# One transformer layer in fp32 on one core: the down product in six blocks and 17 matmuls, scale and variance operations moved from VectorE to ScalarE, the values product ahead of the transposes of x

### What is the reference?

```python
def fp4_quant_dequant(x):                      # blocks of 16 along the last axis
    scale = max(max(abs(xb)) / 6.0, 1e-12)     # of each block
    q = _GRID[searchsorted(_MID, abs(xb / scale))] * sign(xb) * scale

def fp4_linear(x, w):
    return einsum('bsk,nk->bsn', fp4_quant_dequant(x), fp4_quant_dequant(w))

# attention, per batch
q, k, v = (y @ Wq + bq) / 16, y @ Wk + bk, y @ Wv + bv
w = softmax(where(causal, q @ k.T, -inf))
x = layernorm(y + (w @ v) @ Wo + bo)
# FFN
h = silu(fp4_linear(x, w_gate)) * fp4_linear(x, w_up)
out = layernorm(x + fp4_linear(h, w_down))
```

### What was edited?

- Down product: the inner width of 704 is cut into five blocks of 128 rows and one of 64, instead of twice (128, 128, 96 padded to 128). The first five take three matmuls each. The last takes two: its hi part (64 rows) is copied by two DMAs of each step into both halves of hT_x, against a wd_hi whose last block has the weights' hi in rows 0 to 63 and their lo in rows 64 to 127; the second matmul is lo by hi with 64 rows. The transposes of h fill four blocks of psA and two of psB.
- VectorE gives away two small operations of each step: xscale (the scale of x times rstd) and the addition of eps to the variances are now ScalarE activations, the sign going into the weights' scales. The two halves of gate times up, of the block maxima of h and (on ScalarE) of the silu become one operation each over 704 columns; with one group of scores, the row maximum is one reduction instead of two. The max operation of x's rounding moves behind those of hT_lo.
- Order: gate and up lie in banks 0, 1 and 2, 3; both gate halves are computed ahead of both up halves. The values product, and what ScalarE and VectorE do behind it, comes ahead of the transposes of x. ScalarE copies hT_hi earlier in steps with one group of scores.

```diff
-KD = 3
-HPAD = KD * P
+KD = -(-INNER // P)
+ODD = INNER - (KD - 1) * P
...
+        hq = sb("hq", [P, 2, KD * P])
+        hT_hi, hT_lo = sb("hT_hi", [P, KD * P], F32R), sb("hT_lo", [P, KD * P], F32R)
+        hT_x = sb("hT_x", [P, P], F32R)
...
         def gate_bank(a):
-            return score_bank(2 * a)
+            return score_bank(a)
         def up_bank(a):
-            return score_bank(2 * a + 1)
+            return score_bank(2 + a)
+        def both_halves(which):
+            return psS[:, :].rearrange("p (w a n) -> p w a n", a=2, w=2)[:, which, :, 0:HALF]
+        def in_halves(row):
+            return row.rearrange("p (a n) -> p a n", a=2)
+        def h_bank(a):
+            return (psA[:, :], slice(0, ROWS)) if a == 0 else (psB[:, 0:KD * P - ROWS], slice(ROWS, KD * P))
...
+            wait(sp, w_lo_set, len(w_banks))
+            sp.dma_start(wd_hi[ODD:P, KD - 1, :].bitcast(F32), wd_lo[0:ODD, KD - 1, :].bitcast(F32)).then_inc(wd_moved, 16)
             for t in range(BATCH * TILES + LAG):
+                if exists(t - 5, BATCH * TILES):
+                    wait(sp, hT_hi_set, 2 * (t - 4))
+                    for half in range(2):
+                        sp.dma_start(hT_x[half * ODD:(half + 1) * ODD, :].bitcast(F32),
+                                     hT_hi[0:ODD, (KD - 1) * P:KD * P].bitcast(F32)).then_inc(hT_moved, 16)
...
-                    wait(pool, x_scale, after_tile(it, t - 2, 4, 4))
+                    wait(pool, xscale_set, after_tile(it, t - 2, more=1))
...
-                    act.activation(hT_hi[:, a, :], ps[:, 0:HPAD], ACT.Copy).then_inc(hT_hi_set, 1)
-                def silu(a):
-                    wait(act, gate_done, after_tile(it, t - 3, 2, a + 1))
-                    wait(act, h_done, after_tile(it, t - 4, 2, a + 1))
-                    act.activation(gate[:, a * HALF:(a + 1) * HALF], gate_bank(a)[:, 0:HALF],
-                                   ACT.Silu).then_inc(silu_done, 1)
+                    bank, cols = h_bank(a)
+                    act.activation(hT_hi[:, cols], bank, ACT.Copy).then_inc(hT_hi_set, 1)
+                def copies_h():
+                    if has(5):
+                        copy_h(0)
+                        copy_h(1)
...
-                if has(3):
-                    wait(act, turned_x, after_tile(it, t - 3, more=1))
-                    act.activation(xT_hi[:, :], x_bank[:, 0:H], ACT.Copy).then_inc(xT_hi_set, 1)
...
+                if has(3):
+                    wait(act, turned_x, after_tile(it, t - 3, more=1))
+                    act.activation(xT_hi[:, :], x_bank[:, 0:H], ACT.Copy).then_inc(xT_hi_set, 1)
...
+                early = not has(0) or groups(i) == 1
+                if early:
+                    copies_h()
+                for item in work:
+                    copy_work(it, *item)
                 if has(2):
                     size_of(x_quant, t - 2, xp[:, :].bitcast(F32), xv[:, :], x_abs)
-                for item in work:
-                    copy_work(it, *item)
+                    wait(act, x_scale, after_tile(it, t - 2, 3, 2))
+                    wait(act, rstd_set, t - 1)
+                    wait(act, x_quant, after_tile(it, t - 4, 4, 4))
+                    act.activation(xscale[:, t % 2, :], xsize[:, t % 2, :], ACT.Identity,
+                                   scale=rstd1(t - 2)).then_inc(xscale_set, 1)
...
-                if has(5):
-                    copy_h(0)
-                    copy_h(1)
+                if not early:
+                    copies_h()
                 if has(3):
-                    silu(0)
-                    silu(1)
+                    wait(act, gate_done, after_tile(it, t - 3, more=1))
+                    wait(act, h_done, after_tile(it, t - 4, more=1))
+                    act.activation(in_halves(gate), both_halves(0), ACT.Silu).then_inc(silu_done, 1)
                 if has(1):
                     wait(act, ln1, after_tile(it, t - 1, 4, 4))
                     act.activation(nx1[:, (t - 1) % 6, :], z1[:, :], ACT.Identity, scale=-1.0,
                                    bias=mv1[:, 0:1]).then_inc(nx1_set, 1)
+                if has(1) or has(6):
+                    if has(6):
+                        wait(act, ln2, after_tile(it, t - 6, 3, 3))
+                    wait(act, rstd_set, t - 1)
+                    act.activation(ve[:, :], moments[:, :, 1], ACT.Identity, bias=eps[:, :]).then_inc(var_set, 1)
...
-                def gated(tile, a):
-                    wait(dve, silu_done, after_tile(it, tile, 2, a + 1))
-                    wait(dve, up_done, after_tile(it, tile, 2, a + 1))
-                    wait(dve, h_quant, after_tile(it, tile - 1, 4, 1))
-                    dve.tensor_tensor(h[:, a * HALF:(a + 1) * HALF], gate[:, a * HALF:(a + 1) * HALF],
-                                      up_bank(a)[:, 0:HALF], ALU.mult).then_inc(h_done, 1)
...
+                if has(0):
+                    wait(dve, v_hi_set, after_tile(it, t, more=1))
+                    dve.tensor_tensor(v_lo[:, t % V_SLOTS, :], value_bank[:, 0:H], v_hi[:, t % V_SLOTS, :].bitcast(F32),
+                                      ALU.subtract).then_inc(v_lo_set, 1)
                 if has(3):
                     wait(dve, xT_hi_set, after_tile(it, t - 3, more=1))
                     dve.tensor_tensor(xT_lo[:, :], x_bank[:, 0:H], xT_hi[:, :].bitcast(F32),
                                       ALU.subtract).then_inc(xT_lo_set, 1)
...
-                    for c in range(groups(i)):
-                        wait(dve, scores_done, after_group(it, t, c + 1))
-                        lo, hi = c * ROWS, min((c + 1) * ROWS, (i + 1) * P)
-                        dve.tensor_reduce(chunk_max[:, c:c + 1], psS[:, lo:hi], AX.X, ALU.max).then_inc(max_part, 1)
-                        if c == 0 and groups(i) > 1:
-                            h_magics()
-                    wait(dve, max_part, after_group(it, t, groups(i)))
-                    dve.tensor_reduce(neg_max[:, :], chunk_max[:, 0:groups(i)], AX.X, ALU.max,
-                                      negate=True).then_inc(max_merged, 1)
+                    if groups(i) == 1:
+                        wait(dve, scores_done, after_group(it, t, 1))
+                        dve.tensor_reduce(neg_max[:, :], psS[:, 0:(i + 1) * P], AX.X, ALU.max,
+                                          negate=True).then_inc(max_merged, 1)
...
-                if has(2):
-                    magics(x_magic, x_abs, t - 2, xp[:, :])
...
-                if has(1) or has(6):
-                    if has(1):
-                        wait(dve, ln1, after_tile(it, t - 1, 4, 4))
-                    if has(6):
-                        wait(dve, ln2, after_tile(it, t - 6, 3, 3))
-                    wait(dve, rstd_set, t - 1)
-                    dve.tensor_scalar(ve[:, :], moments[:, :, 1], EPS, None, ALU.add).then_inc(var_set, 1)
+                if has(2):
+                    magics(x_magic, x_abs, t - 2, xp[:, :])
                 if has(3):
-                    gated(t - 3, 0)
-                    gated(t - 3, 1)
-                    h_max(t - 3, 0)
-                    h_max(t - 3, 1)
-                    wait(dve, h_scale, after_tile(it, t - 3, 4, 2))
+                    wait(dve, silu_done, after_tile(it, t - 3, more=1))
+                    wait(dve, h_quant, after_tile(it, t - 4, 4, 1))
+                    wait(dve, up_done, after_tile(it, t - 3, more=1))
+                    dve.tensor_tensor(in_halves(h), in_halves(gate), both_halves(1), ALU.mult).then_inc(h_done, 1)
+                    wait(dve, h_done, after_tile(it, t - 3, more=1))
+                    block_max(h_scale, h, hamax[:, :])
+                    wait(dve, h_scale, after_tile(it, t - 3, 3, 1))
...
-                    wait(dve, rstd_set, t)
-                    wait(dve, x_quant, after_tile(it, t - 3, 4, 4))
-                    dve.tensor_scalar(xscale[:, (t - 1) % 2, :], xsize[:, :], rstd1(t - 1), -1.0 / NUDGE,
-                                      ALU.mult, ALU.mult).then_inc(x_scale, 1)
...
-                if has(3):
-                    wait(pe, x_quant, after_tile(it, t - 3, 4, 4))
-                    wait(pe, h_done, after_tile(it, t - 4, 2, 2))
-                    for k in range(KH):
-                        mm = pe.transpose(x_bank[:, k * P:(k + 1) * P], xq[:, (t - 3) % 2, k * P:(k + 1) * P], ident[:, :])
-                    mm.then_inc(turned_x, 1)
                 if has(0):
                     if has(4):
-                        wait(pe, silu_done, after_tile(it, t - 4, 2, 2))
+                        wait(pe, h_done, after_tile(it, t - 4, more=1))
                     else:
                         wait(pe, v_lo_set, after_tile(it, t - 1, more=1))
                     for k in range(KH):
...
                         mm = three(value_bank[:, 0:V_COLS], yT_hi[:, k, cols], yT_lo[:, k, cols],
                                    wvo_hi[:, k, :], wvo_lo[:, k, :], k == 0, k == KH - 1)
```

(156 more changed lines are left out.)

1 line of the change is left out of this document (removed).

### What does the profiler show before the change?

How to read it: one execution, slowest core, us unless ns; L and a number is a source line. 1 busy time by engine, 2 the same in 40 slices (tenths; PEclk the granted TensorE clock), 3 DMA queues, 4 the chain that set the end, 5 groups by cost and what they waited for, 6 DMA issues and landing times.

```text
span 2173.1 us, 40518 instructions
## 1 busy us (share of the span) xinstructions
PE 2060.7 (95%) x14296; PEld 1935.8 (89%) x14296; DVE 1670.4 (77%) x4153; ACT 1341.8 (62%) x2623; POOL 1331.1 (61%) x1309
## 2 busy tenths in 40 slices
PE   4799999999999999999999999999999999999996
PEld 3699998999889998999989999899988999889986
DVE  7787679877787768876688767987678876887665
ACT  1466567665676566665576656766666665666553
POOL 3476557655676547765577655866467655676545
PEclk7899999999999999999999999999999999999998
DMA  2000000000000000000000000000000000000000
GB/s 79 10 16 18 8 18 21 21 18 16 11 21 18 18 18 21 21 9 18 18 21 18 21 6 19 21 18 18 9 18 21 21 18 17 19 21 11 9 6 17
DMA packets 39178, 39.36 MB, mean 18 GB/s; under 512 B 3521, under 2 KB 38722, under 8 KB 38978
## 3 DMA queue, kind: packets, MB, share of 16 engines
q1 hardware_dynamic: 38978, 36.78, 5.3%
HBM read 19.99 MB, written 16.78 MB: 17 GB/s over the span
## 4 chain that ended last, share of the span: by engine, by line
PE 72%; DVE 17%; issue 5%; POOL 3%; ACT 2%; DMA 0%; SPq 0%; DVEq 0%; POOLq 0%; ACTq 0%
PE psS L875 12%; PE psS L877 12%; PE psS L876 12%; PE psO L875 8%; PE psO L877 7%; PE psO L876 7%; PE psA L1017 2%; PE psB L1017 2%; DVE xscale L864 2%; DVE pT_lo L721 2%; DVE chunk_max L779 2%; PE psA L1043 1%; PE psB L1043 1%; PE psC L875 1%; DVE ffn L735 1%
## 5 line engine op out<-in xcount | busy, mean ns | idle before, releaser
L555 ACT ACTIVATE probs<-psS,exp_bias 128x128 f32<-128x128 f32 (+15 forms) x128 | 149.7, 1169 | 431.5 <-DVE exp_bias L793 431.5
L434 POOL TENSOR_TENSOR ffn<-ffn,hinv 128x704 f32<-128x704 f32 x128 | 178.1, 1391 | 329.8 <-DVE hinv L853 327.3
L460 POOL TENSOR_TENSOR ffn<-ffn 128x704 f32<-128x704 f32 x128 | 217.6, 1700 | 251.4 <-DVE ffn L746 251.4
L875 PE MATMUL psS<-wgu_hi,xT_hi 128*128 128x352 f32 x1024 | 340.2, 332 | 14.0 <-ACT probs L555 12.5
L875 PE MATMUL psO<-v_hi,pT_hi 128*128 128x256 f32 x1088 | 324.5, 298 | 21.4 <-DVE pT_lo L721 21.4
L877 PE MATMUL psS<-wgu_hi,xT_lo 128*128 128x352 f32 x1024 | 329.5, 322 | 0.0
L876 PE MATMUL psS<-wgu_lo,xT_hi 128*128 128x352 f32 x1024 | 329.3, 322 | 0.0
L877 PE MATMUL psO<-v_hi,pT_lo 128*128 128x256 f32 x1088 | 308.0, 283 | 0.0
L876 PE MATMUL psO<-v_lo,pT_hi 128*128 128x256 f32 x1088 | 307.7, 283 | 0.0
L875 PE MATMUL psS<-yT_hi,qT_hi 128*128 128x512 f32 (+3 forms) x640 | 242.3, 379 | 0.0
L875 PE MATMUL psO<-wd_hi,hT_hi 128*128 128x256 f32 x768 | 221.1, 288 | 19.0 <-DVE hT_lo L727 19.0
(11 more groups left out here) (155 smaller groups left out, 6284.4 us busy)
## 6 DMA issues: line engine op xcount, KB each, us to landing
y_in<-in_L_attn_y_all SPq DMA_DIRECT2D x32, 512.0 KB, 3.9
out<-x SPq DMA_DIRECT2D x128, 128.0 KB, 1.7
nx<-in_L_ffn_w_down SPq DMA_DIRECT2D x1, 704.0 KB, 6.9
ffn<-in_L_ffn_w_gate SPq DMA_DIRECT2D x1, 640.0 KB, 5.2
ffn<-in_L_ffn_w_up SPq DMA_DIRECT2D x1, 640.0 KB, 5.7
probs<-in_L_attn_Wq SPq DMA_DIRECT2D x1, 256.0 KB
probs<-in_L_attn_Wk SPq DMA_DIRECT2D x1, 256.0 KB
probs<-in_L_attn_Wv SPq DMA_DIRECT2D x1, 256.0 KB
```

What stands on the lines that cost most here:

```text
L434: pool.tensor_tensor(blocks(out), blocks(src), spread(inv, n), ALU.mult).then_inc(done, 1)
L460: pool.tensor_tensor(hv, hv, hp.bitcast(F32), ALU.add).then_inc(h_quant, 1)
L555: act.activation(probs[:, t % 2, 0:(i + 1) * P], psS[:, 0:(i + 1) * P], ACT.Exp, bias=exp_bias[:, t % 2:t % 2 + 1], accum_out=row_sum[:, t ...
L875: pe.matmul(dst, a_hi, b_hi, start=first, stop=False)
```

### How long did it take before?

| | before |
|---|---|
| time, median of 3 (lowest to highest) | 2175.83 us (2175.64 to 2177.07) |
| the profiled execution's own time | 2174.91 us |
| its span in the profile | 2173.1 us |
| TensorE (PE) busy | 2060.7 us, 95% |
| VectorE (DVE) busy | 1670.4 us, 77% |
| ScalarE (ACT) busy | 1341.8 us, 62% |
| GpSimd (POOL) busy | 1331.1 us, 61% |
| mean granted TensorE clock | 0.988 of full |
| chain that ended last | PE 72%, DVE 17%, issue 5%, POOL 3%, ACT 2% |
| PE idle before the down product, for hT_lo (DVE) | 19.0 us in 39 waits |
| PE idle before the product with V, for pT_lo (DVE) | 21.4 us in 35 waits |
| PE idle before the transposes of x, for late (POOL) | 14.2 us in 24 waits |
| PE idle before the gate product, for probs (ACT) | 12.5 us in 30 waits |
| store of out, from issue to landing (median) | 1.7 us for 128 KB |

### What did the forecast say?

The prediction took TensorE to bound most of the kernel, with gaps only in the short steps. From 2176 us it took 15 us for the matmuls removed and 23 us for gaps filled: 2138 us, range 2116 to 2160.

### Faster or slower?

The edit hardly moved the run time (-0.39%).

| | time, us (runs) | ratio to before, 95% interval |
|---|---|---|
| before, same chip | 2175.86 (6) | |
| after | 2167.57 (6) | 0.9961 (0.9951 to 0.9972) |

The change makes the kernel 8.3 us faster. The forecast was 38 us; the time lies 7.6 us above its range, which ended at 2160 us.

The account below looks back on a forecast made before the run.

Parts of the forecast that it names:

- taking one matmul of 18 away saves 0.117 us a step, 15 us: Down product on TensorE: one matmul fewer of 18 counts in full, 0.117 us each, 15 us for 128.
- -23 us for relief and order: TensorE's gaps, near 48 us in eight sequences: VectorE's relief and the values product's new place return about half, 23 us.
- TensorE bounds the long steps, and the short ones have gaps that relief can fill: TensorE is busy 98.8 of 100 us in longer steps; short steps leave gaps, 3.1 us in 40 and 1.6 in 50.
- the copy of the last block by DMA lands in time: Between ScalarE's copy of hT_hi and the second last matmul: gate, up and fifteen down matmuls should cover the DMA copy.
- the strongest way to a slower kernel: DMA copy half a microsecond late each step, ScalarE reaching hT_hi late: 64 us more, about 2200 us; slower had chance 0.09.

### Why the prediction missed

**The main cause.** The change swaps three matmuls of 128 rows for one of 128 and one of 64, and TensorE pays for going from 128 to 64 rows and back. With 128 rows in that last matmul, and nothing else altered, the changed kernel took 2129.95 us instead of 2167.57: the 64-row matmul cost 37.6 us, 0.29 us in each of 128 steps, and ate most of the gain of 45.8 us that the rest of the change brings. In the timeline of a long step the matmul of 64 rows starts 0.21 us behind its predecessor, the next one 0.31 us behind it and the one after that 0.23 us later, where 0.12 us is usual: 0.39 us in all, of which the short steps, which wait for others anyway, hide a part. The weights of the matmul are loaded as it starts and not one matmul ahead, and so are those of the first full one behind it. With two matmuls of 64 rows in a row the kernel took 2182.76 us, only 15.2 us or 0.12 us a step more, and the second had its weights loaded ahead; with 96 rows it took 2130.82 us, as with 128. So the cost is in the switch, there and back: each adds 0.09 us ahead of its first matmul and 0.10 to 0.11 us behind it. The Trainium skill, "TensorEngine Tiling (Array Packing)", section "Key Properties", says that a change of tiling mode drains TensorE. Its section "Available Configurations" lists modes of 128, 64 and 32 rows. If a matmul of 64 rows runs in the 64-row mode, that rule has it drain TensorE twice between full ones, and one of 96 rows not at all; the traces agree in where the distances grow (0.21 and 0.31 us around 64 rows, 0.11 to 0.13 us around 96).

**The step that failed** is the forecast that taking one matmul of 18 away saves 0.117 us a step, 15 us. It priced all matmuls that were left at the distance of full ones. With all of them full, 17 and the copies by DMA took 12.1 us less than 18 without copies (2129.95 and 2142.09 us), near the forecast; but the 17 of the change are not all full, and as made the last block costs 25.5 us more than three full matmuls (2167.57 and 2142.09 us). The term was -15 us and came out as +25.5 us, 40.5 us off; the other term, -23 us for relief and order, came out as -33.6 us and took 10.6 us of the miss away.

**That TensorE bounds the long steps, and the short ones have gaps that relief can fill:** held. By the starts of the down products in the timelines (means of six sequences), from one to the next:

| us a sequence | the five distances from steps 0 to 4 | the other eleven | sum |
|---|---|---|---|
| before | 64.5 | 195.1 | 259.6 |
| after | 61.1 | 197.5 | 258.6 |
| after, 128 rows in the last matmul | 60.6 | 193.1 | 253.7 |

The five short distances gave 3.4 us a sequence, and the long ones took 2.4 of it back: over eight sequences 27 and 19 us. With 128 rows in the last matmul the eleven long ones are 4.3 us shorter, 0.39 us each, which is what the timeline shows around the 64-row matmul.

**That relief and order give about half of the gaps back, 23 us:** the mechanism held, the size was low. The changed kernel with 18 full matmuls and no copies by DMA has relief and order, and as many matmuls as the kernel before; it took 2142.09 us against 2175.70 before, 33.6 us less. By the profiles, TensorE's idle time (the span less its busy time) fell from 112.4 to 86.1 us, by 26.3 us, where the forecast had 23; the rest lies in its busy time, which fell from 2060.7 to 2054.1 us with the same number of matmuls. Why it fell is open. Of the 33.6 us the new order is worth 16.9 us (2146.84 us with the transposes of x put back ahead, 2129.95 without, both with 17 full matmuls). The other 16.7 us are left for the operations taken from VectorE, the merged halves and the earlier copies of hT_hi; this number is a difference, and none of these was measured alone.

**The sum** with what the runs measured is 2175.7 - 33.6 - 12.1 + 37.6 = 2167.6 us; each term is the difference of two runs. Without the switch it was 2130 us, inside the range of 2116 to 2160.

**That the copy of the last block by DMA lands in time:** held. It takes 1.8 us from issue to landing, and TensorE waited 0.2 us for it in the whole kernel. What the forecast named as the strongest way to a slower kernel, this copy late in each step with 64 us in all, did not happen; the loss came on TensorE, where the forecast had looked at counts of matmuls only.

### What carries over to other kernels?

Count a matmul by its rows as well as by its columns: one of 64 rows among matmuls of 128 cost 0.29 us more a step here than the same one padded with zeros to 96 or 128 rows. Where the operands have zeros there anyway, let it have all 128 rows; if 64 rows must be, put all such matmuls next to each other, so that the switch is paid once. And when a matmul is taken away and TensorE's busy time rises (2060.7 to 2087.4 us), look at the distances between starts and at when the weights are loaded: such a stall stands in the busy time and in no list of waits.

### What was not expected of the hardware?

- The switch between 128 and 64 rows: 0.39 us above the usual distances in a long step, at a granted clock of 1.00; it is seen as a load of weights that starts with its matmul instead of 0.12 us ahead. 96 rows: no cost (2130.82 us against 2129.95).
- The order of the transposes of x and the values product was worth 16.9 us with full matmuls but only 8.9 us beside the 64-row one (2176.51 against 2167.57 us). The profiles show where the rest went: the order saves about as much idle time in both pairs, but beside the 64-row matmul it raises TensorE's busy time from 2076.9 to 2087.4 us, and with 128 rows not (2041.8 and 2041.1 us). Behind the 64-row matmul the transposes of x lose less to the switch than the values product does: the seven distances from one matmul ahead of it on are together 0.34 us longer than with 128 rows, against 0.39 us (medians of 127 steps). Why was not tried.
- xscale, 16 columns scaled by a value per row, took VectorE 1.27 us at the median in the kernel before, but 0.14 us at its fastest. From what its line's instructions show (duration min/median/max in ns) and the timeline around one of them:

```profile
L864 DVE TENSOR_SCALAR xscale<-xsize,rstd x128: 141/1270/1273, 73.8 to 2131.3; 128x16 f32<-128x16 f32 x128
```

```profile
1103.91 1.39 POOL L434 TENSOR_TENSOR ffn<-ffn,hinv 128x704 f32<-128x704 f32 x1
1104.07 1.27 DVE L864 TENSOR_SCALAR xscale<-xsize,rstd 128x16 f32<-128x16 f32 x1
```

  It ends at 1105.34 us, just behind the operation of GpSimd at 1105.30 us. All of its 126 slow instances start behind the same operation of GpSimd and end 0.03 us after it, and the two fast ones had none beside them. So the 160 us that its row put down were mostly a wait for GpSimd, which ScalarE, with 308 ns for the same work, does not share; no run moved this operation alone. The Trainium skill, "SBUF — State Buffer", section "SBUF: two separate sides", says that GpSimd and some operations of VectorE, tensor_scalar as here among them, use one shared pair of ports that one operation holds exclusively until its end, and that ScalarE has its own; the trace agrees.
